# Transposed scores in pairs of PSUM banks with one exponential per pair, in the four later attentions of an eight-layer kernel

## What was changed

In A1, A2, AS and A3 (not in the first attention): the four banks that were `ps_t` and `ps_m` become two pairs; a step fills one pair with two heads' transposed scores, and one exponential reads the pair (1024 columns, 768 in AS). The turned maxima go into the rotation of the `ps_s` banks. Scores run 13 ahead instead of 11. The products whose results nobody reads become fewer in the loop: in A1 and A3 20 become 8 (all in the first group), in A2 16 become none, in AS 24 become 4; between the leading scores they become 18 instead of 22 (AS 12 instead of 11). Those ahead of a stage (12, or 24) become 6, 3 and 2, the later ones issued behind the steps of the norm. At the end the outputs of the first three groups are turned and divided before the last group's last products with the values; the last group's follow by themselves.

```diff
-WARM = {"A1": 12, "F1": 12, "A2": 12, "AS": 24, "F2": 12, "A3": 12, "F3": 12}
-LEAD = 11
+GAP_FILL = (6, 3, 2)
+LEAD = 13
 STRIPS_AT = (0, 6, 8, 10)
+STEPS = {"A1": 4, "A2": 4, "AS": 2, "A3": 4}
...
+        ps_pair = [ctx.enter_context(nc.psum_tensor(f"ps_t{i}", [128, 1024], F32)) for i in range(2)]
+        ps_t = [ps_pair[0][:, 0:512], ps_pair[0][:, 512:1024], ps_pair[1][:, 0:512]]
+        ps_m = ps_pair[1][:, 512:1024]
         ps_s = [ctx.enter_context(nc.psum_tensor(f"ps_s{i}", [128, 512], F32)) for i in range(3)]
-        ps_t = [ctx.enter_context(nc.psum_tensor(f"ps_t{i}", [128, 512], F32)) for i in range(3)]
         ps_av = ctx.enter_context(nc.psum_tensor("ps_av", [128, 512], F32))
-        ps_m = ctx.enter_context(nc.psum_tensor("ps_m", [128, 512], F32))
...
+        def step_at(ph, g, k):
+            return STEPS[ph] * g + k
+        def pair_view(ph, g, k):
+            w = 384 if ph == "AS" else 2 * S
+            return ps_pair[step_at(ph, g, k) % 2][:, :].rearrange("p (n s) -> p n s", n=2)[:, :, 0:w]
+        def score_order(ph):
+            per = 8 // STEPS[ph]
+            users = [("S", n) for n in range(LEAD)] + [("MT", 0)]
+            for g in range(NG):
+                for k in range(STEPS[ph]):
+                    ahead = LEAD + 8 * g + per * k
+                    users += [("S", n) for n in range(ahead, min(ahead + per, 8 * NG))]
+                    if k == STEPS[ph] - 1 and g + 1 < NG:
+                        users.append(("MT", g + 1))
+            return {user: i % 3 for i, user in enumerate(users)}
+        score_bank = {ph: score_order(ph) for ph in TAIL}
...
+            def pair_exponentials(ph, bt, g, k):
+                e = step_at(ph, g, k)
+                wait(act, "st_ready", cnt.at("st_ready", ph, bt, e))
+                nkt, kp = ATT[ph]["nk"] // 128, k // 2
+                if k % 2 == 0:
+                    if g >= 2:
+                        wait(act, "av_ready", cnt.at("av_ready", ph, bt, nkt * (g - 2) + 2 * kp + 1))
+                    else:
+                        pph, pbt, pg = group_before(ph, bt, g, 2)
+                        if pph:
+                            wait(act, "av_ready", cnt.at("av_ready", pph, pbt, nkt * pg + 2 * kp + 1))
+                h0 = HEAD_T[2 * k]
+                src = pair_view(ph, g, k)
+                w = src.shape[-1]
+                nc.scalar.activation(prob[:, g % 2, h0:h0 + 2, 2 * S * kp:2 * S * kp + w], src, ACT.Exp).then_inc(sig["exp_done"], 1)
...
+                last_step = STEPS[ph] - 1
                 for g in range(NG):
-                    if g >= 2:
-                        read_values(ph, bt, g - 2)
-                    for k in range(4):
-                        for half in range(2):
-                            if unit_at(ph, k, half) is not None:
-                                exponentials(ph, bt, g, unit_at(ph, k, half))
-                            if slots(ph).get((g, k, half)) == "MT" and g + 1 < NG:
-                                maxima_T(ph, bt, g + 1)
-                for g in (2, 3):
-                    read_values(ph, bt, g)
-                turned_outputs(ph, bt)
+                    for k in range(STEPS[ph]):
+                        if k == 0 and g >= 2:
+                            read_values(ph, bt, g - 2)
+                        pair_exponentials(ph, bt, g, k)
+                        if k == last_step and g + 1 < NG:
+                            maxima_T(ph, bt, g + 1)
+                        if g == NG - 1 and k == last_step // 2:
+                            read_values(ph, bt, NG - 2)
+                read_values(ph, bt, NG - 1)
+                turned_outputs(ph, bt, ps_t[0])
...
+            score_reader = {}
+            def take_score_bank(i, reader, value):
+                if i in score_reader:
+                    wait(pe, *score_reader[i])
+                score_reader[i] = (reader, value)
...
-                if c == 0 and ph != "A0" and not opened and (g == 0 or n % 2 == 0):
-                    keep_clock(1, ps_t[TURN[turn]])
...
-            def opening_mask(ph, bt, g, n):
-                turn, kp = unit(ph, g, n) % 8, n // HG
-                wait(pe, "exp_done", cnt.at("exp_done", ph, bt, unit(ph, g, n)) - BACK[turn])
-                bank = ps_t[TURN[turn]]
-                if n % 2 == 0:
-                    keep_clock(3 if ph == "AS" else 1, bank)
-                if ph == "A2":
-                    pe.matmul(bank[:, :].rearrange("p (c s) -> p c s", c=2), ident_b[:, :], mask_T[:, 2 * kp:2 * kp + 2, :], start=True, stop=False)
-                else:
-                    pe.matmul(bank[:, 0:384], ident_b[:, :], caus_T[:, :], start=True, stop=False)
...
+            def open_pair(ph, bt, g, k):
+                e = step_at(ph, g, k)
+                wait(pe, "exp_done", cnt.at("exp_done", ph, bt, e) - 2)
+                if e == 0:
+                    wait(pe, "sq_done", cnt.at("sq_done", ph, bt, 1))
+                if e == 1:
+                    wait(pe, "sq_done", cnt.at("sq_done", ph, bt, 2))
+                    if ph == "AS":
+                        wait(pe, "sk_done", cnt.at("sk_done", ph, bt, NG - 1))
+                pair = pair_view(ph, g, k)
+                if g == 0 and ph != "A2":
+                    keep_clock(2, ps_pair[e % 2][:, 0:512])
+                for n in range(2):
+                    if ph == "A2":
+                        kp = k // 2
+                        pe.matmul(pair[:, n, :].rearrange("p (c s) -> p c s", c=2), ident_b[:, :], mask_T[:, 2 * kp:2 * kp + 2, :], start=True, stop=False)
+                    elif ph == "AS":
+                        pe.matmul(pair[:, n, :], ident_b[:, :], caus_T[:, :], start=True, stop=False)
+            def own_transposed(ph, bt, g, k):
+                opened = ph in ("A2", "AS")
+                pair, h0 = pair_view(ph, g, k), HEAD_T[2 * k]
+                if k == 0:
+                    wait(pe, "mt_read", cnt.at("mt_read", ph, bt, g))
+                for c in range(2):
+                    for n in range(2):
+                        kt, strip = 2 * (k // 2) + c, slice(STRIP * (h0 + n), STRIP * (h0 + n + 1))
+                        mm = pe.matmul(pair[:, n, S * c:S * (c + 1) - seen(ph, kt)], kst[bt.parity][strip, g, kt * 128:(kt + 1) * 128],
+                                       qmx[strip, g % 2, seen(ph, kt):], start=not opened, stop=not opened or c == 1)
+                mm.then_inc(sig["st_ready"], 1)
...
+                    take_score_bank(score_bank[ph]["MT", g], "mt_read", cnt.at("mt_read", ph, bt, g))
+                    bank = ps_s[score_bank[ph]["MT", g]]
...
+            def fill_gap(*names):
+                keep_clock(GAP_FILL[0], ps_t[2])
+                for name in names:
+                    pe.wait_ge(own_var, norm_at(name))
+                    keep_clock(GAP_FILL[1], ps_t[2])
+                    pe.wait_ge(own_rstd_done, norm_at(name))
+                    keep_clock(GAP_FILL[2], ps_t[2])
...
-                keep_clock(WARM[ph], ps_t[2])
+                fill_gap(*(("IN", ph) if ph == "AS" else (ph,)))
...
-                    keep_clock(1 if ph == "AS" else 2, ps_t[0])
+                    if n % 2:
+                        keep_clock(2 if ph == "AS" else 3, ps_m)
                 maxima_T(ph, bt, 0)
+                steps, nkt = STEPS[ph], ATT[ph]["nk"] // 128
                 for g in range(NG):
-                    for k in range(4):
-                        for half in range(2):
-                            if half == 0:
-                                for n in range(2):
-                                    if ATT[ph]["mask"] in ("full", "causal") and unit_at(ph, k, n) is not None:
-                                        opening_mask(ph, bt, g, unit_at(ph, k, n))
-                                ahead = LEAD + 8 * g + 2 * k
-                                for n in range(ahead, min(ahead + 2, 8 * NG)):
-                                    scores(ph, bt, n // 8, n % 8)
-                                transposed(ph, bt, g, k)
-                            elif g and (k == 1 or k == 3 and ph != "AS"):
-                                for kt in (k - 1, k):
-                                    values(ph, bt, g - 1, kt)
-                            if slots(ph).get((g, k, half)) == "MT" and g + 1 < NG:
-                                maxima_T(ph, bt, g + 1)
-                for kt in range(ATT[ph]["nk"] // 128):
+                    for k in range(steps):
+                        open_pair(ph, bt, g, k)
+                        ahead = LEAD + 8 * g + 8 // steps * k
+                        for n in range(ahead, min(ahead + 8 // steps, 8 * NG)):
+                            scores(ph, bt, n // 8, n % 8)
+                        own_transposed(ph, bt, g, k)
+                        if 0 < g < NG - 1 and k % 2:
+                            for kt in (k - 1, k):
+                                values(ph, bt, g - 1, kt)
+                        if g == NG - 1 and k < nkt // 2:
```

(141 more changed lines are left out.)

## What the kernel has to compute

```python
# x (8,256,128), ctx (8,512,128); 16 heads of 8
x = x + xattn0(layernorm(x), ctx);          x = x + ffn0_quantised(layernorm(x))
x = x + xattn1(layernorm(x), ctx);          x = x + moe1(layernorm(x))          # "A1", "F1"
x = x + xattn2(layernorm(x), ctx, mask)                                          # "A2"
x = x + block2(layernorm(x))   # causal self-attention "AS" on 256 keys, then moe "F2"
x = x + xattn3(layernorm(x), ctx, mask);    x = x + moe3(layernorm(x))          # "A3", "F3"

def xattn(q_in, kv_in):        # every attention
    scores = einsum('bhqd,bhkd->bhqk', heads(q_in @ Wq + bq), heads(kv_in @ Wk + bk)) * scale
    attn = softmax(where(mask, scores, -inf))
    return merge(einsum('bhqk,bhkd->bhqd', attn, heads(kv_in @ Wv + bv))) @ Wo + bo
```

## The kernel as it stood

| | us |
|---|---|
| median time, 3 runs | 634.88 (634.73 to 635.1) |
| the profiled execution's own time | 631.85 |
| its span, slowest core (core 4) | 629.7 |
| spans of the 8 cores | 626.3, 607.8, 608.4, 609.8, 629.7, 609.8, 613.7, 622.8 |
| mean granted clock of the 8 cores | 0.936, 0.981, 0.953, 0.978, 0.908, 0.978, 0.973, 0.949 |
| core 4: busy TensorE / VectorE / ScalarE / GpSimd | 567.9 / 363.1 / 324.1 / 159.7 |

### Profiler output for the unedited kernel

One profiled execution on the slowest core, in us unless ns is written; L12 is line 12 of the kernel. 1 busy time (PEld: TensorE's weight loads), 2 busy tenths in 40 slices (PEclk: granted clock), 3 DMA queues, 4 the chain that ended last, 5 costly groups with the idle time before them and its releaser, 6 DMA issues.

```text
span 629.7 us, 11309 instructions; the slowest of 8 cores (607.8 to 629.7 us)
## 1 busy us (share of the span) xinstructions
PE 567.9 (90%) x4224; PEld 327.9 (52%) x4228; DVE 363.1 (58%) x901; ACT 324.1 (51%) x664; POOL 159.7 (25%) x342
## 2 busy tenths in 40 slices
PE   5378999999999998699899999999999988999895
PEld 2234555555555554454344489444454477344595
DVE  4566898888888885436564042464153255652243
ACT  1036878888888888446154545145323332154451
POOL 5243334343444222310211122011011322013040
PEclk9657999999999999979885899999996899976999
DMA  5927273653776700042400000600200002600000
GB/s 146 243 70 183 66 189 80 201 131 91 158 216 187 208 19 3 28 139 67 117 1 2 1 2 1 200 2 1 68 0 1 2 2 86 183 1 1 1 1 9
DMA packets 42401, 48.88 MB, mean 78 GB/s; under 512 B 6566, under 2 KB 26300, under 8 KB 42348
## 3 DMA queue, kind: packets, MB, share of 16 engines
q1 hardware_dynamic: 42348, 48.17, 27.6%
HBM read 35.11 MB, written 13.04 MB: 76 GB/s over the span
## 4 chain that ended last, share of the span: by engine, by line
PE 71%; DVE 10%; issue 8%; ACT 4%; DMA 3%; POOL 2%; SPq 2%; POOLq 0%; DVEq 0%; ACTq 0%
PE ps_av L1122 14%; PE ps_s L1073 14%; PE ps_t L1054 9%; PE ps_t L1088 7%; PE ps_s L1400 5%; PE ps_t L1379 4%; DVE mx L1524 3%; PE ps_m L1129 2%; ACT prob L839 2%; PE ps_m L1143 1%; PE ps_m L1180 1%; PE ps_m L1148 1%; PE ps_m L1192 1%; PE ps_s L1379 1%; PE ps_t L1316 1%
## 5 line engine op out<-in xcount | busy, mean ns | idle before, releaser
L839 ACT ACTIVATE prob<-ps_t 128x512 f32<-128x512 f32 (+1 forms) x368 | 199.6, 592 | 85.7 <-PE ps_t L1088 83.6
L1524 DVE TENSOR_REDUCE mx<-ps_s 128x1 f32<-128x512 f32 x320 | 204.5, 683 | 59.2 <-PE ps_s L1073 58.4
L1073 PE MATMUL ps_s<-kst,qst 32*128 32x512 f32 (+2 forms) x384 | 138.5, 520 | 16.6 <-DVE mx L1524 9.1
L1088 PE MATMUL ps_t<-qmx,kst 32*128 32x256 f32 x736 | 111.6, 351 | 2.2 <-ACT prob L839 2.0
L1122 PE MATMUL ps_av<-prob,vaug 128*32 128x256 f32 (+1 forms) x1472 | 106.2, 412 | 3.2 <-ACT avs L888 3.2
L1073 PEld LDWEIGHTS ps_s<-kst,qst 32*128 32x128 f32 x384 | 57.8, 199 | 89.0 <-issue 51.8
L1054 PE MATMUL ps_t<-ident_b 128*128 128x512 bf16 x305 | 96.3, 409 | 0.3
L1088 PEld LDWEIGHTS ps_t<-qmx,kst 32*128 32x128 f32 x736 | 69.3, 200 | 20.7 <-issue 15.3
L688 POOL CAST mpart<-mx 128x8 bf16<-128x8 f32 x48 | 10.8, 226 | 228.7 <-DVE mx L1524 166.6
L1122 PEld LDWEIGHTS ps_av<-prob,vaug 128*32 128x32 f32 x1472 | 41.0, 115 | 36.9 <-issue 6.2
L1054 PEld LDWEIGHTS ps_t<-ident_b 128*128 128x128 bf16 x305 | 26.9, 100 | 41.4 <-issue 20.7
(11 more groups left out here) (270 smaller groups left out, 707.4 us busy)
## 6 DMA issues: line engine op xcount, KB each, us to landing
kst<-k_parts SPq DMA_DIRECT2D x32, 256.0 KB, 4.7
k_parts<-k_hi SPq DMA_DIRECT2D x22, 256.0 KB, 3.3
w_ffn<-in_F_w SPq DMA_DIRECT2D x18, 256.0 KB, 4.1
qst<-q_parts SPq DMA_DIRECT2D x32, 128.0 KB, 5.2
kst<-k_parts SPq DMA_DIRECT2D x3, 1024.0 KB, 5.5
k_parts<-k_lo SPq DMA_DIRECT2D x11, 256.0 KB, 4.7
ctxT<-in_ctxT SPq DMA_DIRECT2D x8, 256.0 KB, 3.4
q_parts<-q_hi SPq DMA_DIRECT2D x16, 128.0 KB, 2.4
```

Of the source, the lines that this page charges most:

```text
L839: nc.scalar.activation(dst[:, S * kt:S * kt + w], ps_t[TURN[unit(ph, g, n) % 8]][:, 0:w], ACT.Exp).then_inc(sig["exp_done"], 1)
L1073: pe.matmul(ps_s[TURN[i]][:, 0:nk], q_strips[strip, g, q * 128:(q + 1) * 128], kst[bt.parity][strip, g, 0:nk], start=True, stop=True).then ...
L1088: mm = pe.matmul(dst, kst[p][strip, g, kt * 128:(kt + 1) * 128], qmx[strip, g % 2, seen(ph, kt):], start=not opened, stop=not opened or c ...
L1524: dve.tensor_reduce(mx[:, buf, i:i + 1], src, AX.X, ALU.max, negate=True).then_inc(sig["max_done"], 1)
```

## Measured

The kernel now needs 6.7% less time.

The changed kernel takes 591.93 us (median of 4 runs, 590.88 to 595.67), the kernel before 634.99 beside it; the ratio is 0.9329, 95% interval 0.926 to 0.9398. Times here and in the experiments are judged by executions in which no die was held back; of the kernel with thinned products alone two such runs are left.

What follows compares the result with a forecast made beforehand. TensorE was taken to set the pace in the four later attentions' loops. Unread products 17 us plus split end 5 minus longer exponentials and pairs 4 gave 18 us less: 617 us, range 602 to 634.

Steps and rivals of the forecast that it cites:

- the pairs of banks were booked as a cost: Four later attentions: longer exponentials, and a pair comes free only as a whole; charged 1 us a stage, 4 us.
- what leaves TensorE's queue shortens the stage: Loops of A1, A2, AS, A3: TensorE sets the pace, so removing unread products saves time; 17 us counted.
- The price of the unread products: Loops and between leading scores: 31 us gross, about 55% counted, 17 us, for overlap and other waits.
- The division and the value products taken out of the end: Stage ends: splitting off the last group's outputs saves some 1.2 us a stage, 5 us.
- The rival, a lower clock in A2 (some 640 us) and for longer in the other stages,: Without unread products the clock falls, A2 from 29 to some 45 us; slower by over 0.2%: 0.16.
- TensorE sets the pace: Loops of the four later attentions: TensorE busy 27.24 of 29.00 us in A2, ScalarE at most 17.63, VectorE 15.66.
- That core 4 is the slowest again: Whole kernel: the other cores have the same products to lose and stay below core 4.
- The other cores had been put at 608 to 614 us: Whole kernel: cores other than core 4 stand at 608 to 614 us with a higher clock.

## Afterwards

### Why the prediction was wrong

The change took 43.1 us off (634.99 to 591.93), where 18 were forecast. The main cause is the fourth bank for the transposed scores together with the thinner unread products: the changed kernel with three banks in place of the two pairs took 631.9 us, 40 more, with just as few unread products.

- **The step that failed: the pairs of banks were booked as a cost.** The prediction charged 1 us a stage, 4 in all, because the exponentials become longer and a pair comes free only as a whole. The pairs are the gain, together with the thinning. With the old number of unread products in the new layout the kernel took 610.1 us: 25 us less than before (22 against the 631.8 us timed beside it) without one product fewer in the loops. With the pairs, the turned maxima in the score banks and the thinned products, but the old lead, start and end, it took 597.0.
- **A second step failed with it: what leaves TensorE's queue shortens the stage.** With the unread products thinned out in the kernel before and nothing else, TensorE worked 4.4 us less in A2 on core 4, and A2 became 2.0 us shorter; the kernel took 628.7 and 631.6 us, beside 631.8. The waits that the products had filled came to light, 2.9 us of matmuls waiting for exponentials in A2, and A2's clock fell from 1.00 to 0.94 on core 4 and 0.74 on core 2.
- **Why a bank is worth that.** With three banks TensorE opens the next one only when ScalarE has read what that bank held before, mostly three exponentials back. In the three-bank run A2's matmuls waited 3.2 us for exponentials on the core where the clock stayed at 1.00 (2.4 GHz), and A2 took 52.0 us there, against 47.6 with two pairs. On the other seven cores A2's clock was at its lower level (1.2 GHz) for part of the time, with means of 0.78 to 0.91; with two pairs it was 1.00 on all eight. On the slowest core of that run A2 took 60.6 us at 0.80, A3 62.9 at 0.67; with two pairs, on core 4, 47.6 at 1.00 and 47.6 at 0.86. So the bank keeps the clock up in A2; that it does so by sparing TensorE idle moments is argued and not shown. Just before the clock fell on that slowest core TensorE was busy 4.21 of 5.00 us, against 4.95 at the same place with two pairs, but the core that kept its clock had only 4.27. The Trainium skill, "TensorE: Matmul & The Clock Gate", section "A second HAM failure mode: psum-queue depth-cycling", tells of a kernel that cycles through PSUM banks and so leaves TensorE idle for moments, often enough that its clock swings between the two levels. These traces agree on seven cores of eight: under 1.00 with three banks, 1.00 with two pairs, on the same products; on the eighth the idle moments came without the swing.
- **The price of the unread products.** Of their gross time of 31 us 55% was counted, 17, on the ground that they partly overlap their neighbours and TensorE would meet other waits. Put back into the new layout they cost 18.2 us (591.9 to 610.1). That the two agree is luck: the count gives 4 to 5 us to each stage, and measured on core 4 they cost 1.0 in A1, 5.8 in A2, 12.8 in AS and 1.2 in A3, since with them the clock was higher in A1 and A3 and lower in AS. The gross price was too high as well: 0.39 us each by the mean of A2's group, 0.29 on the way (5.8 us for 20).
- **The division and the value products taken out of the end**, 5 us in the sum, are not to be seen: with the old end the kernel took 594.3 us, ranges overlapping, and A2 0.2 us more. The last group's products that left the end are still done, ahead of it, which may be why.
- **The rival, a lower clock in A2 (some 640 us) and for longer in the other stages,** did not come about in A2, which ran at 1.00. With the products thinned in the old layout, and with three banks in the new one, it did, on 15 of 16 cores of the two profiled executions. In AS it came in part with the change itself: 1.00 on six of eight cores before, 0.76 to 0.87 on all eight after, so that AS gains little on those six.
- **Right:** in the new layout TensorE sets the pace (in A2 it is busy 45.91 of 47.60 us), and the exponentials' own time does not matter: two of 512 columns in place of one of 1024 gave 592.3 us. That core 4 is the slowest again is chance: in the four timed runs of the changed kernel it was core 4, 1, 6 and 4. The other cores had been put at 608 to 614 us; cores 0 and 7 were at 626.3 and 622.8.

The interaction is what a sum of terms missed: thinning alone gives about 3 us at most, the new layout with the old products 22 to 25, both 43. Nor is the gain only one of the clock: on cores with a mean clock of 1.00 A1, A2 and A3 each became 9.4 to 9.6 us shorter.

Not settled: what brings the clock down, in AS above all, where with more unread products in the new layout it was lower (53.2 us at 0.71, against 40.4 at 0.83), and which of lead, filled gaps and end brings AS from 46.0 to 40.4. The turned maxima had to leave their own bank to make room for the fourth one, so the pair alone was not tried.

### What to carry to other kernels

In this kernel the products that nobody reads sat where TensorE would otherwise wait. The removal of such products is priced by first asking what the engine meets in their place; here it was a bank not yet released, and thinning paid only with one bank more. A wait of a weight load that costs nothing today, because matmuls queued ahead cover it, is the first to look at before the cover is taken away. And a bank that holds a small, rarely read result is a candidate to be shared, if a rotation that stalls can have it.

### What the runs showed of the hardware

- A high busy share does not tell the clock: in the loop of A1 before, TensorE was busy 27.90 of 28.00 us at a mean granted clock of 0.67, in A2 27.24 of 29.00 at 1.00. In A1 it had been busy 9.40 of the 9.50 us before the clock fell.
- More unread products did not always mean a higher clock: with them back in the new layout it was higher in A3 (1.00 against 0.86) and lower in AS (0.71 against 0.83), on core 4.
- One exponential over two banks took 1.025 us for 1024 columns, against 0.595 for 512 columns in one bank; reading the pair as one neither cost nor gained anything that shows in the kernel's time (591.9 us, and 592.3 with two exponentials).
